# Light chain's token tiles: float16 halves made on token partitions and turned by DMA transposes instead of TensorE transposes

**Profiler page.** How to read it: one execution, slowest core, us unless ns; L and a number is a source line. 1 busy time by engine, 2 the same in 40 slices (tenths; PEclk the granted TensorE clock), 3 DMA queues, 4 the chain that set the end, 5 groups by cost and what they waited for, 6 DMA issues and landing times.

```text
span 414.0 us, 7454 instructions; the slowest of 8 cores (408.8 to 414.0 us)
## 1 busy us (share of the span) xinstructions
PE 346.2 (84%) x2544; PEld 237.9 (57%) x2544; DVE 318.8 (77%) x899; ACT 304.4 (74%) x648; POOL 149.9 (36%) x200
## 2 busy tenths in 40 slices
PE   1661979688999898999998997757999999999884
PEld 0541667467667445567564774423777756556772
DVE  3679629989679995968789869887777897786633
ACT  3877799989877898294999786974455989764522
POOL 1217254683743237412354151042145130324223
PEclk9985799999999999999999998975899999999968
DMA  7971713410002010000010000000000000000100
GB/s 172 317 255 26 196 69 112 153 53 2 25 2 79 0 34 18 2 0 3 2 25 0 2 2 25 1 2 1 2 0 2 3 1 2 0 2 0 40 2 13
DMA packets 7278, 17.02 MB, mean 41 GB/s; under 512 B 664, under 2 KB 5528, under 8 KB 6728
## 3 DMA queue, kind: packets, MB, share of 16 engines
q1 hardware_dynamic: 7240, 16.54, 13.2%
HBM read 16.02 MB, written 0.52 MB: 40 GB/s over the span
## 4 chain that ended last, share of the span: by engine, by line
PE 33%; ACT 27%; DVE 19%; issue 10%; POOL 7%; DMA 2%; SPq 1%; POOLq 0%; ACTq 0%; DVEq 0%
PE bank L655 10%; ACT L933 10%; PE bank L656 9%; PE bank L657 9%; DVE X L1438 3%; ACT hTh L1044 3%; POOL hTl L1610 2%; DMA xa<-in_x_dram 2%; ACT sg L1035 2%; ACT Wh L941 1%; DVE drive L1483 1%; ACT kqv L996 1%; DVE sg L1391 1%; POOL stat L1565 1%; PE bank L673 1%
## 5 line engine op out<-in xcount | busy, mean ns | idle before, releaser
L1610 POOL TENSOR_TENSOR hTl<-sg,hTh 128x256 f16<-128x256 f32 (+5 forms) x76 | 65.1, 857 | 162.8 <-ACT hTh L1044 162.4
L933 ACT ACT_TABLE_LOAD x60 | 77.0, 1283 | 13.5 <-PE bank L657 8.1
L655 PE MATMUL bank<-yTh,Wh 128*128 128x256 f16 (+1 forms) x192 | 62.3, 324 | 15.5 <-POOL yTl L1600 8.4
L656 PE MATMUL bank<-yTl,Wh 128*128 128x256 f16 (+1 forms) x192 | 62.4, 325 | 0.0
L657 PE MATMUL bank<-yTh,Wl 128*128 128x256 f16 (+1 forms) x192 | 62.3, 324 | 0.0
L1035 ACT ACTIVATE sg<-bank 128x256 f32<-128x256 f32 (+5 forms) x76 | 32.3, 427 | 35.3 <-PE bank L657 27.2
L655 PE MATMUL bank<-Wh,hTh 128*128 128x256 f16 (+1 forms) x184 | 51.5, 280 | 6.4 <-POOL hTl L1610 6.0
L1391 DVE SCALAR_TENSOR_TENSOR sg<-bank,sg 128x256 f32<-128x256 f32 (+5 forms) x76 | 35.7, 471 | 22.9 <-PE bank L657 12.7
L656 PE MATMUL bank<-Wl,hTh 128*128 128x256 f16 (+1 forms) x184 | 51.2, 278 | 0.0
L657 PE MATMUL bank<-Wh,hTl 128*128 128x256 f16 (+1 forms) x184 | 51.1, 278 | 0.0
L1438 DVE SCALAR_TENSOR_TENSOR X<-pj,sm,X 128x256 f32<-128x256 f32 (+1 forms) x72 | 41.2, 587 | 8.1 <-ACT X L1101 7.3
(11 more groups left out here) (190 smaller groups left out, 909.4 us busy)
## 6 DMA issues: line engine op xcount, KB each, us to landing
xa<-in_x_dram SPq DMA_DIRECT2D x8, 256.0 KB, 3.2
drive<-in_wpack_dram SPq DMA_DIRECT2D x2, 1024.0 KB, 10.4
tok<-in_x_dram SPq DMA_DIRECT2D x4, 256.0 KB, 5.4
mine_y<-in_wpack_dram SPq DMA_DIRECT2D x1, 1024.0 KB, 14.1
pj<-in_wpack_dram SPq DMA_DIRECT2D x1, 1024.0 KB, 15.5
tok<-in_x_dram SPq DMA_DIRECT2D x2, 512.0 KB, 4.2
X<-in_wpack_dram SPq DMA_DIRECT2D x1, 1014.0 KB, 16.6
pj<-in_wpack_dram SPq DMA_DIRECT2D x1, 896.0 KB, 4.9
```

The costliest lines, as they stand in the source:

```text
L655: pe.matmul(dst, lhs[0], rhs[0], start=first, stop=False, skip_group_check=True)
L656: pe.matmul(dst, lhs[0], rhs[1], start=False, stop=False, skip_group_check=True)
L933: act.preload_act_table_set(functions)
L1610: pool.tensor_tensor(hTl[0:m, n % HR, 0:cols], sg_of(which, u, i)[0][0:m], hTh[0:m, n % HR, 0:cols], ALU.subtract).then_inc(h_lo, 1)
```

**Old kernel.**

| what | value |
|---|---|
| time, median of 3 runs | 415.89 us (415.34 to 415.96) |
| the profiled execution's own time | 415.82 us |
| span of its slowest core (core 0) | 414.0 us |
| spans of the 8 cores | 408.8 to 414.0 us |
| TensorE matmuls busy | 346.2 us (84%), 2544 instructions |
| VectorE busy | 318.8 us (77%), 899 instructions |
| ScalarE busy | 304.4 us (74%), 648 instructions |
| GpSimd busy | 149.9 us (36%), 200 instructions |
| chain of waits by engine | PE 33%, ACT 27%, DVE 19%, issue 10%, POOL 7%, DMA 2% |

**Reference program.**

```python
x = layernorm(x + L0_attn(x))     # gated cumulative sums, then a 256->2x1024->256 SwiGLU
x = layernorm(x + L0_ffn(x))      # base matmul + shared and routed rank-16 terms (6 experts, top 2)
x = layernorm(x + L1_attn(x))     # in-projection 256->512, 4-tap convolution, silu, scan over tokens,
                                  # gate, out-projection
x = layernorm(x + L1_ffn(x))      # 8 experts of 176, top 2, and a shared SwiGLU of 352

# L0_ffn, cut:
base_out   = x @ W_base + b_base
shared_out = (x @ A_s) @ B_s
gates      = softmax(x @ W_router + b_router); top_k = 2
routed_out = sum over chosen experts of w * (x @ A_r[e]) @ B_r[e]

# L1_attn, cut:
proj  = x @ in_proj_w.T
conv  = silu(conv_b + sum_k shifted(proj, k) * conv_w[:, k])
dt    = softplus(conv . dt_w + dt_b)
s[t]  = exp(dt * A) * s[t-1] + dt * Bp * conv[t]          # the scan
y     = (Cp * s + Dp * conv) * sigmoid(x @ gate_proj_w.T) @ out_proj_w.T
```

**Change tried.** In the light chain, the four half-and-turn steps change place. ScalarE copies the normalised float32 tokens, as they lie in `tok`, to a float16 high half, VectorE subtracts to get the low half, and both halves lie with tokens on partitions in rows 1 and 2 of `X[s]`. SyncE's queue then turns each half with one DMA transpose for each unit and stage into `xTh` or `xTl` (24 transposes in all: 16 of 128x512 and 8 of 128x1024 float16). TensorE's transposes for the light chain and their 24 bank claims go. Because the halves lie in `X[s]`, ScalarE now waits for the end of the scan of unit u - 2 before the first half and not only before the copy of `h112`. The reload of `tok` waits for the halves rather than for the transposes. GpSimd's three `own` semaphores become one. All order strings and the bank plan are merged anew.

```diff
 # DMA queue of SyncE (chain_b)
                     if c:
-                        sp.wait_ge(full[s].sem, LIGHT[u - SETS, "T", 2, 1])
+                        sp.wait_ge(half_hi[s].sem, half_hi[s].at(c, 0))
+                        sp.wait_ge(half_lo[s].sem, half_lo[s].at(c, 0))
                     sp.dma_start(tok[s][:, 0:tiles, :], tokens(u)).then_inc(tok_in[s].sem, 16)
                     yield
+                    for stage in (1, 2):
+                        for part, (ok, to) in enumerate(((half_hi, xTh), (half_lo, xTl))):
+                            sp.wait_ge(ok[s].sem, ok[s].at(c, stage))
+                            sp.dma_start_transpose(x_turned(to, u), half_of(s, u, part)).then_inc(xT_in[s].sem, 16)
+                            yield
 # TensorE (chain_b)
-                    def turned(stage):
-                        for k in range(KD):
-                            dst = claim(("B", u, "T", stage, k))
-                            pe.wait_ge(normed[s].sem, normed[s].at(c, stage))
-                            turn(dst, (lambda t: tok[s][:, t, :]) if stage == 1 else final_tok(u), tiles, k).then_inc(full[s].sem, 1)
-                            yield
-                    yield from turned(1)
                     dst = claim(("B", u, "h112", 0, 0))
-                    pe.wait_ge(xT_lo[s].sem, xT_lo[s].at(c, 2))
+                    pe.wait_ge(xT_in[s].sem, xT_in[s].at(c, 32))
...
-                    yield from turned(2)
...
-                            pe.wait_ge(xT_lo[s].sem, xT_lo[s].at(c, 4))
+                            pe.wait_ge(xT_in[s].sem, xT_in[s].at(c, 64))
 # ScalarE (chain_b)
-                    yield from turned(1)      # xTh[k] <- PSUM bank, once for each k
+                    def halved_hi(stage):
+                        act.wait_ge(normed[s].sem, normed[s].at(c, stage))
+                        for t0, t1, z in token_runs(u) if stage == 2 else [(0, tiles, tok[s][:, 0:tiles, :])]:
+                            ins = act.activation(halved(u, 0, t0, t1), z.rearrange("p t (k c) -> p t k c", c=P), ACT.Copy)
+                        ins.then_inc(half_hi[s].sem, 1)
                     if c == 0:
                         act.wait_ge(piece_lo, PIECES if s else EARLY)
                     else:
                         wait_drawn(act, u - SETS, CT)
+                    halved_hi(1)
+                    yield
...
-                    yield from turned(2)
+                    halved_hi(2)
+                    yield
...
+                        if j == 0:
+                            act.wait_ge(xT_in[s].sem, xT_in[s].at(c, 64))
                         act.activation(X[s][:, j, 0:n], pj[s][:, j, 0:n], ACT.Identity, ...)
 # VectorE (chain_b)
-                    yield from turned(1)      # xTl[k] <- PSUM bank - xTh[k], once for each k
+                    def halved_lo(stage):
+                        dve.wait_ge(half_hi[s].sem, half_hi[s].at(c, stage))
+                        for t0, t1, z in token_runs(u) if stage == 2 else [(0, tiles, tok[s][:, 0:tiles, :])]:
+                            ins = dve.tensor_tensor(halved(u, 1, t0, t1), z.rearrange("p t (k c) -> p t k c", c=P),
+                                                    halved(u, 0, t0, t1), ALU.subtract)
+                        ins.then_inc(half_lo[s].sem, 1)
+                        yield
+                    yield from halved_lo(1)
...
-                    yield from turned(2)
+                    yield from halved_lo(2)
 # new views
+        def half_of(s, u, part):
+            return X[s][:, 1 + part, 0:unit(u)[2]].bitcast(F16)
+        def x_turned(to, u):
+            n = unit(u)[2]
+            return to[u % SETS][:].rearrange("p k n -> p (k n)")[:, 0:KD * n].rearrange("p (m t) -> p m t", t=P)
+        def token_runs(u):
+            slot, own = OWNED.get(u, (None, None))
+            tiles = unit(u)[1]
+            return [(0, tiles, tok[u % SETS][:, 0:tiles, :])] if slot is None else \
+                [(0, own, tok[u % SETS][:, 0:own, :]), (own, own + 1, mine_tok[:, slot:slot + 1, :])]
+        def halved(u, part, t0, t1):
+            return half_of(u % SETS, u, part).rearrange("p (k t c) -> p t k c", k=KD, c=P)[:, t0:t1]
```

More of the change, by code:

```diff
@@ L143 @@
 ORDER = {
[L144 to L161, removed]
@@ L162 @@
-    "POOL": ("ABAAABBBAAAAAHHBBABAHBAHBHHHBHAAAAAHBLHBHHHHHHBBBABBARAHLHBLBBAAHRHRHBBHHAABBHBALHHHAAAHLHHLHHAAAARH"
-             "BRBHHBRHHHHBBBHBLHHHHTTTTHLTHHHLRHHHRHRHHHHHHHHTTTTHTHTHHHHHHHHHHHHHHT"),
-    "SP": ("AWWWRBWWLWWWABWWWAWWWBALBRLRTT"),
-}
[L166 to L170, removed]
+    "PE": ("AAAAAAAABBAABBBABAABBBBHHBHHBBAAHHHHHAAAAAAHHAHAHHHHHAHBBAAHHHHBBBBBBHBHHHHHHHHHBHAAHHHHHBHHBBHLHLLH"
+           "HHHAAAAAAHHALHLABBHHLBHABAABBBBBRHBRRLLLBLHBBHRHRHHHHRHHHHLHHHHHRLLHHRRHHHHRHHHHHAAHHRAAAAARRLAALLAL"
+           "HHAHALAHLHHHLLHHHHHBBHHBBBBBBBLLLLBHHHRHHRRRBLHHHBBRHRHHHLRRLHHHHHHTHHHHTRRRRHHHHHHHHRHHHRHRHHHHHHLH"
+           "LLHHHHHTTLTTLHHLTTRRRLLTTLLHRHHRHTHRLHHHHTLLHHHHHHTHHRRRRHHHHHHHHHRHHHHRHRHHHHTHHHHHHHHTTTTHHTHHHHTT"
+           "HHHHHHHTHHHHHHHHHHHHHHHHTHHHHHHHHHHHHHHHHHHHHHHHHHHHHHHHHHH"),
@@ new lines @@
+    "ACT": ("AWWAWAWWABAAAAAAAWAAWBBWWBBBBBABBAWWAAABBBWAWAAAWAWAAHBHHABBBBAHBAHABABBAAABHAAAAHBBWHHWWHWHWAWBBHHA"
+            "AAAHBHBBABBBHWAAABWAHAAHBHBBWWHHWWHHALAHHHHBHHLBBLBBHHBHBBABAABAAABBAAAALHLBRBHHBBABBABBLBBBBAARAAHH"
+            "ALRALLBLLALLLBBBRBHLHBRBBHLHBLHLHLLLRHHHHABABLLLLRHRABRRRRHHHRRRRHHLRHHAARRRARAAAAARRRRAALAALHAHLAHL"
+            "HAAAHHAHHLHBBAAAAABBBBBBBBBBLRLLLLLLLLLHRHLHLHRLLBHLHRBRBBHBLLHHLLBHHRBBBHHBBHHHRRRRRRRRRHRHHRHHRRRR"
+            "HRRRRLHHHHHLHHTTLHTHHTTLTTTTLTRLRRLLLTTLLLLLLRLHLRHHLHTLLLHHHTLRLLLHHHHRRRRRRRRRHRHRHRHRRRHHRRRHRHHH"
+            "HTTHTTTTTTTTHHHHTTHHHHHHHHHTHHHHTHHHHHHHHHHHHHHHH"),
@@ new lines @@
+    "DVE": ("WAWWAWAWWBWWABBAAAWAWAAAAAAAWAAAABWAWWBBBWBWAHWHBBABBBBBABBBBHBHAWAAAHAHBWWAAAABBHAAAWAAAAHAWWLWLHLH"
+            "WAHWBLHABBBLBHAWWHWBBBBLHLLLBBBLBBBBHBLLLLLLLLRRBRLARABBRAHALALHLAAAALAALAAAABARARRRBBBRBRRRRLRRRLRH"
+            "BBBBBBBLBBBBRBLLHLLLRLRLLRLHLHRLLLRHHLLLLLRRLLRRRLRLLRLHLLLLLRLHBALLHRRLRRHRAARRRRRRRRRRLRLRRALRLRLA"
+            "ALALALLLLLLHAAAALAAAHLALLLHLAAALLHALBBRRRRRRRRLLLLBLLLBLBBLLBLRHRLRRRRLHRRRRRRLRBBBBLHHRBBBLRRRRHRBB"
+            "BBRRHBLRLHLLHLLLRRLRRRLRRRHRRRHRRHLLRLLLRLHRRRRLRHRRHRRRLRHRLLLLLTTLLLLLLLHTTTLTRRRLLRLRLTLTTTTRRRRR"
+            "RTTRRRRRRLTTRLLLLLLLLLRLHTLTHTTTTRLHTTTTRTRTTTLTLRHHLLRLLLLLHLHLLHLRRLRRRHRRRRRRHRHHHRRHHRRRRRHRHRRR"
+            "RRHRHTTHHTTTTHTHTTTHTHTTTTTHTHHHTTTHTHTTTTHTTTTTTTTHTHHHHHHHHHHHHHHHHHTTTT"),
@@ new lines @@
+    "POOL": ("ABAAABBBAAAAAHHBBABAHBAHBHHHBHAAAAAHBLHBHHHHHHBBBABBARALHLBBBHAAHRBHBRHHHBBAAHABHLHHAAAHLHHLHHAAAABR"
+             "BBHHRHHRHBBHBBHHHHLHHHHHHTTLTRTLTRHHRHHHHHHHHHTTTTHTHHTHHHHHHHHHHHHHHT"),
+    "SP": ("AWWWRBWWLWWWABWWWAWWWBLLARRLLLBRRRLLLLLRRRRRLLRRLLRRTT"),
+}
+BANKS = ("2345672345672345672345672345672345672367234567234562763452736452427356427356427356742356423564236542"
+         "3765423765423765423654236542736542736542735624735624735624735624735462735273527346527346527346523746"
+         "5273425642426542627354354364324327432743274327274274327563275463275463254632564532764532746543625746"
+         "2574625746257462572547654327654327654327654327643276543276543276543276543276543")
@@ L221 @@
         _halves = range(-(-UNITS[_u] // 2))
-        for _k in ([("T", 1, 0), ("T", 1, 1), ("h112", 0), ("route", 0), ("spread", 0), ("hw", 0)]
-                   + [("out", h) for h in _halves] + [("T", 2, 0), ("T", 2, 1)] + [("pj", j) for j in range(CT)]
+        for _k in ([("h112", 0), ("route", 0), ("spread", 0), ("hw", 0)]
+                   + [("out", h) for h in _halves] + [("pj", j) for j in range(CT)]
                    + [("dtp", 0)] + [("dt", j) for j in range(CT)]):
@@ L415, in two_postnorm_layers @@
         z_ok, var, rstd, normed = both("z_ok", 0), both("var", 2), both("rstd", 2), both("normed", 2)
-        xT_hi, xT_lo = both("xT_hi", 4), both("xT_lo", 4)
+        half_hi, half_lo, xT_in = both("half_hi", 2), both("half_lo", 2), both("xT_in", 64)
         h_in = both("h_in", 1)
@@ L522, in released @@
                 return z_ok[s].sem, LIGHT_Z[u, 1, j]
-            signal, n = {"T": (xT_lo, 2 * (i - 1) + j + 1), "h112": (h_in, 1), "route": (logits, 1),
+            signal, n = {"h112": (h_in, 1), "route": (logits, 1),
                          "spread": (partsT_ok, 1), "hw": (hw_ok, 1), "pj": (pj_in, j + 1), "dtp": (dt_in, 1),
@@ L559, in tail_bank, with x_of @@
             return bank[banks.place[("T", g) + tile]]
+        def half_of(s, u, part):
[3 more added lines that the diff above has]
+            return to[u % SETS][:].rearrange("p k n -> p (k n)")[:, 0:KD * n].rearrange("p (m t) -> p m t", t=P)
+        def x_of(to, u, k):
+            n = unit(u)[2]
+            return to[u % SETS][:].rearrange("p k n -> p (k n)")[:, k * n:(k + 1) * n]
+        def token_runs(u):
[5 more added lines that the diff above has]
```

(18 more changed lines are left out.)

**Predicted.** It took full TensorE (180 to 240, 300 to 360 us) and TensorE's wait for the light chain (240 to 300 us) as the bounds. 415.9 - 8 + 5 = 413 us, range 403 to 427 us.

**Effect.** New time over old: 1.0204, so slower.

The changed kernel takes 423.16 us (median of 4 runs) against 415.62 us before: a ratio of 1.0204 with a 95% interval of 1.0141 to 1.0266, so it is slower by about 7.5 us. One of the four runs (431.44 us) fell into a slower state with a lower granted clock on one die; ratios leave such runs out, the medians given here do not. The profiled execution took 423.53 us; the spans of its cores are 416.3 to 421.3 us.

A forecast was written before the change was run, and what follows sets the result against it.

The forecast's parts named there:

- the sum of 8 us gained and 5 us lost: Whole kernel: 415.9 us, less 8 us from dropped TensorE transposes, plus 5 us of added light-chain latency, gives 413 us.
- The freed time: TensorE, light chain: 64 dropped transposes at 0.273 us free 17.5 us, of which 40 to 50% becomes gain.
- the term of 8 us: TensorE, light chain: about 8 us gained, 40 to 50% of the 17.5 us of dropped transposes.
- TensorE's idle time from 240 to 300 us: TensorE was taken as busy for 47.7 us there, at clock 0.83, and waiting for the light chain.
- The latency: Light chain, two-tile unit: norm to last low half takes 4.5 us instead of 1.9 us, 2.6 us more each stage.
- a loss of 5 us in all: Last unit's two stages cost 5 us together; units around 240 to 300 us add some, orders hide part; 5 us total.
- order strings made for the new lengths: All engines: newly made order strings can hide part of the added transfer latency; no separate size given.
- The rival that was named: Transposing transfers on one queue take 7 us a stage, not 3.2; three exposed stages add 12 us, about 425 us; slower: 0.42.

**Why the prediction was wrong.**

**The outcome and its cause.** The kernel was predicted slightly faster, 413 us, and came out slower, 423.16 us against 415.62 us (ratio 1.0204, interval 1.0141 to 1.0266). The time lay within the range of 403 to 427 us, but the direction was missed. The cause is the new merge of the instruction orders, not the transposes and not the waiting for transfers. With the 24 DMA transposes left out and the halves written unturned, the old order takes 414.92 us and the new order 422.02 us: 7.1 us for the order alone. Inside it the loss arises between 216 and 290 us: the new order up to 216 us with the old one behind took 414.35 us, the new order up to 290 us with the old one behind 423.59 us. The step that failed is the sum of 8 us gained and 5 us lost. The gain was 0 to 2 us, the landing still exposed about 1 us, and the merge that hides the rest of the landing, which the sum counted as free, cost 7.1 us.

**What the order does there.** The new order puts the last attention piece, a feed-forward tile and transposes of the tail ahead of the fourth unit's projections. This fills the time in which a transfer would be awaited. But TensorE then waits 3.69 us for ScalarE, which is busy with that attention piece and a table load of 1.28 us on either side of it, and runs 18 feed-forward matmuls at 0.21 us each before the projections, which begin 10.2 us later than before. Of these, 5.4 us are there already when the unit's second normalisation starts (249.23 us before, 254.60 us after): there TensorE runs 24 feed-forward matmuls and four for the third unit's scan ahead of the fourth unit's first-stage outputs. The other 4.8 us come between that and the projections. The unit's scan ends 11.3 us later, and the last feed-forward net's large group, which needs its owned tile, starts 17.0 us later. The changed kernel's chain of work that ended last runs through all these steps up to the projections, with no transfer among them. The third unit's scan, which starts 8.8 us later in the same stretch, is not on it. In the two runs with the new order up to 216 or 290 us, the end follows the net's first tile by the same 91.2 to 92.8 us on every core, and the tile starts some 9 us later in the second. So the runs show the stretch; that the fourth unit's steps in it carry the loss is read from the traces, and no run moved them alone.

**The freed time was put at twice its size, and hardly any of it became gain.** The prediction took 64 x 0.273 = 17.5 us of TensorE for the dropped transposes and half of that as gain. In the timeline the next transpose or matmul starts before the record of the last one ends, so a record is longer than a turn on the engine. TensorE's timeline before, for one unit's eight transposes:

```profile
213.47 0.52 PE L673 MATMUL bank<-ident,tok 128*128 128x128 f32 x3 [0.85 <-DVE mine_tok L1216]
213.83 0.27 PE L673 MATMUL bank<-ident,mine_tok 128*128 128x128 f32 x1
213.94 0.49 PE L673 MATMUL bank<-ident,tok 128*128 128x128 f32 x3
214.26 0.27 PE L673 MATMUL bank<-ident,mine_tok 128*128 128x128 f32 x1
214.56 0.28 PE L655 MATMUL bank<-Wh,hTh 128*128 128x256 f16 x1
```

Eight take 1.09 us from the first to the next matmul, 0.136 us each, so 64 are about 8.7 us. With the old order kept and no transfers, 0.2% of the kernel's time was gained, and the interval reaches from 0.4% to none. By that run the term of 8 us should have been between 0 and 2 us; an order merged anew for a kernel without transposes and without transfers was not run. The prediction also took TensorE's idle time from 240 to 300 us for waiting on the light chain. Of the waits in that stretch of the kernel before, 6.3 us are put down to ScalarE's feed-forward tiles, 3.4 us to the light chain (`pj` and `xTl`). The Trainium skill, "TensorE: Matmul & The Clock Gate", section "Part 4: PE-mode transpose", gives about 275 ns for a 128x128 bf16 transpose in one kernel's context; the 273 ns of a float32 record here is close to it, and the 0.136 us from one to the next shows that such a duration is not what a row of them costs.

**The latency was sized well for one stage, and not summed.** The prediction took 4.5 us from the norm to a turned low half of a two-tile unit, against 1.9 us before, and a loss of 5 us in all, since the order might hide part. A transfer landed 2.3 to 4.2 us after issue, 2.6 us in the median, about what the nearest row, a load of 3.2 us, said. But six units go through two stages each, which at the predicted 2.6 us more for a stage is 31 us, and with the engines held in the old order nearly all of it is paid: 445.54 us with the transfers against 414.92 us without, 30.6 us, and TensorE alone waited 28.1 us for the transfers. This is what the new order had to hide.

**The term that was missing: the price of hiding.** The prediction said that order strings made for the new lengths could hide part of the latency, and gave that no price. They hide nearly all of it: with the transfers the changed kernel took 423.16 us, without them 422.02 us, and the intervals overlap. The price is in the new order, 7.1 us, and it stays when the transfers are taken away. That the order is slow because it was made for the transfers' lengths is argued and not shown, as no run merged it anew for other lengths. The Trainium skill, "DMA: Bandwidth & Descriptors", section "Rules for kernel authors", advises to issue a DMA early, compute meanwhile, and wait late. The runs agree that this hides the landing (30.6 us exposed in one order, about 1 us in the other); they add that the order which hid it was not free, as it put other work ahead of the chain that sets the end.

**The rival that was named came near in time, for another reason.** It was that a transposing transfer would be much slower than a plain one, 7 us for a stage, ending at 425 us. The transfers were not slower than the plain load: 2.6 us in the median against 3.2 us. That the engines are held behind them came true in the old order, where TensorE waited 28.1 us, but in the changed kernel it waited 2.4 us for them. So it is luck that the time fell inside the range, whose upper end stood for slow transfers.

**The clock.** TensorE's granted clock from 240 to 300 us was 0.75, before 0.83. After the 3.69 us wait the matmuls of 256 columns start 0.21 us apart, at the lower level of 1.2 GHz; before the wait they start 0.11 us apart, at 2.4 GHz. The 24 from 240.44 us start 0.21 us apart too. For 18 + 24 matmuls at 0.10 us more each that is some 4 us (an estimate) of the 10.2 us on the slowest core; the kernel before has five such matmuls ahead of its projections. But cores with a like clock from 216 to 290 us lose as much: at 0.88 they took 418.8 to 419.8 us, before 408.8 to 414.0 us, and the quickest core took 416.3 us at 0.93, before 408.8 us at 0.95. And the run with the new order up to 216 us had 0.84 in that stretch, lower than the 0.88 of the kernel before, and lost nothing. So the clock adds to the delay on the slowest core, but does not explain the loss.

**What to carry to other kernels.**

In a kernel whose engines run a fixed merged order, a longer latency can be paid in two ways, as here: as waits where the order is kept, or as time lost in a new order that hides it; price both before counting what the change frees. Ask which chain sets the start of the last large block of work, and what the new order puts ahead of it. And price a row of matmuls or transposes by the distance of their starts, not by the length of a record.

**What the runs showed of the hardware.**

A DMA transpose kept SyncE's queue for 1.17 to 1.29 us in 22 of 24 cases on the slowest core (2.02 and 2.23 us in the others), whether it turned 128x512 or 128x1024 float16, and landed 2.3 to 4.2 us after issue. The low half is issued behind the high one on the same queue, and its issue followed by 1.22 to 2.34 us. The program's DMA packets rose from 7278 to 24429, those under 512 bytes from 664 to 17816, for 24 transposes, while the time of the queue's packets as a share of the 16 DMA engines' span rose only from 13.2% to 17.3%.
